# Graph layer: second application as one 512-wide product and a half, summed on VectorE, with the low part of x on GpSimd

### Which function is being tuned?

```python
Xw = X @ Wv + bv
sj = Xw @ aw[:d, 0]
si = Xw @ aw[d:, 0]
e = leaky_relu(sj[:, None, :] + si[:, :, None] + ab[0], 0.2)
alpha = A * exp(e)
T = alpha / (sum(alpha, -1, keepdims=True) + 1e-12)
H = 0; Xk = X
for k in range(3):
    H = H + Xk @ Wk[k] + bk[k]
    Xk = einsum('bij,bjd->bid', T, Xk)
out = layernorm(x + relu(H))
```

### What was edited?

The high and low parts of v stand side by side in one tile. Where the second application made three 256-wide products for each source block, it makes one 512-wide product (al_hi by both parts) and one 256-wide product (al_lo by the high part). The bank then holds two halves: VectorE's new `hidden_part` takes the right half times the reciprocal plus `g0s`, and `hidden` adds the left half times the reciprocal. VectorE's order in the step changes with it, and its `split_x` goes to GpSimd, between the two `mean` calls.

```diff
-                    nc.tensor.matmul(bank, al_hi[u][:, j, cols], v_hi[u][:, j, :], start=j == 0, stop=False)
-                    nc.tensor.matmul(bank, al_hi[u][:, j, cols], v_lo[u][:, j, :], start=False, stop=False)
-                    end = nc.tensor.matmul(bank, al_lo[u][:, j, cols], v_hi[u][:, j, :], start=False,
+                    if j > 0:
+                        nc.tensor.matmul(bank[:, 0:D], al_lo[u][:, j, cols], v_hi_lo[u][:, j, 0:D], start=False,
+                                         stop=False)
+                    end = nc.tensor.matmul(bank, al_hi[u][:, j, cols], v_hi_lo[u][:, j, :], start=j == 0,
                                            stop=j == NB - 1)
+                    if j == 0:
+                        nc.tensor.matmul(bank[:, 0:D], al_lo[u][:, j, cols], v_hi_lo[u][:, j, 0:D], start=False,
+                                         stop=False)
...
+            def hidden_part(g4, u, b, bank=None):
+
+                dve.wait_ge(t2_done, done(g4, b + 1))
+                bank = ps_u[:, b, :] if bank is None else bank
+                nc.vector.scalar_tensor_tensor(h_part[:, b, :], bank[:, D:2 * D], rcp[u][:, b:b + 1],
+                                               g0s[u][:, b, 0:D], ALU.mult, ALU.add).then_inc(part_done, 1)
 
             def hidden(g4, u, b, bank=None):
 
-                dve.wait_ge(t2_done, done(g4, b + 1))
-                bank = ps_u[:, b, 0:D] if bank is None else bank
-                nc.vector.scalar_tensor_tensor(h[:, b, :], bank, rcp[u][:, b:b + 1], g0s[u][:, b, 0:D],
+                dve.wait_ge(part_done, done(g4, b + 1))
+                bank = ps_u[:, b, :] if bank is None else bank
+                nc.vector.scalar_tensor_tensor(h[:, b, :], bank[:, 0:D], rcp[u][:, b:b + 1], h_part[:, b, :],
                                                ALU.mult, ALU.add).then_inc(h_done, 1)
...
                 g2_low(g4 + 4, 1 - u, 3)
+                hidden_part(g4, u, 0)
+                alpha_low(g4 + 4, 1 - u, 0)
                 hidden(g4, u, 0)
                 if prepare:
                     leave_b(g4 + 8, u, 0)
-                alpha_low(g4 + 4, 1 - u, 0)
+                hidden_part(g4, u, 1)
+                alpha_low(g4 + 4, 1 - u, 1)
                 hidden(g4, u, 1)
                 if prepare:
                     leave_b(g4 + 8, u, 1)
-                alpha_low(g4 + 4, 1 - u, 1)
+                hidden_part(g4, u, 2)
+                residual(g4, u, 0, x_loads)
                 hidden(g4, u, 2)
                 if prepare:
                     leave_b(g4 + 8, u, 2)
-                residual(g4, u, 0, x_loads)
+                hidden_part(g4, u, 3)
+                residual(g4, u, 1, x_loads)
                 hidden(g4, u, 3)
                 if prepare:
                     leave_b(g4 + 8, u, 3)
                     turn_si(g4 + 8, u)
-                residual(g4, u, 1, x_loads)
                 residual(g4, u, 2, x_loads)
                 residual(g4, u, 3, x_loads)
-                if split:
-                    split_x(g4 + 12, 1 - u)
...
+            def both(g4, u=0, split=True):
                 mean(g4, 0)
+                if split:
+                    split_x(g4 + 12, 1 - u)
                 mean(g4, 1)
                 norm(g4, 0)
                 norm(g4, 1)
```

### What does the profiler show before the change?

One profiled execution on the slowest core, in us unless ns is written; L12 is line 12 of the kernel. 1 busy time (PEld: TensorE's weight loads), 2 busy tenths in 40 slices (PEclk: granted clock), 3 DMA queues, 4 the chain that ended last, 5 costly groups with the idle time before them and its releaser, 6 DMA issues. The chain is left out here.

```text
span 341.3 us, 7169 instructions
## 1 busy us (share of the span) xinstructions
PE 330.5 (97%) x2344; PEld 310.9 (91%) x2344; DVE 261.0 (76%) x617; ACT 215.8 (63%) x484; POOL 70.5 (21%) x139
## 2 busy tenths in 40 slices
PE   8999999999999999999999999999999999999890
PEld 7898999989999998999999899999989999998890
DVE  2586868969787896978789687878978687795863
ACT  4476248576575856658586665857666585756664
POOL 1202010402223040221304122130312214031232
PEclk9999999999999999999999999999999999999996
DMA  7625341434434244453324436332543524012013
GB/s 261 293 64 245 126 110 59 180 146 153 186 123 148 76 183 147 144 194 111 133 102 179 152 131 208 107 132 100 185 154 123 215 100 143 35 62 94 22 43 125
DMA packets 13181, 46.85 MB, mean 137 GB/s; under 512 B 1773, under 2 KB 3056, under 8 KB 11120
## 3 DMA queue, kind: packets, MB, share of 16 engines
q1 hardware_dynamic: 10464, 38.83, 32.4%
q10 hardware_dynamic: 2704, 7.87, 5.9%
HBM read 38.28 MB, written 8.42 MB: 137 GB/s over the span
## 5 line engine op out<-in xcount | busy, mean ns | idle before, releaser
L381 PE MATMUL ps_u<-g_hi,al_hi 128*128 128x258 f32 x256 | 72.8, 284 | 0.9 <-DVE h L726 0.7
L385 PE MATMUL ps_u<-g_hi,al_lo 128*128 128x258 f32 x256 | 72.2, 282 | 0.0
L383 PE MATMUL ps_u<-g_lo,al_hi 128*128 128x256 f32 x256 | 72.0, 281 | 0.0
L398 PE MATMUL ps_u<-v_hi,al_lo 128*128 128x256 f32 x252 | 71.1, 282 | 0.0
L396 PE MATMUL ps_u<-v_hi,al_hi 128*128 128x256 f32 x252 | 71.0, 282 | 0.0
L397 PE MATMUL ps_u<-v_lo,al_hi 128*128 128x256 f32 x252 | 70.8, 281 | 0.0
L494 ACT ACTIVATE g_hi<-ps_a 128x256 fp32r<-128x256 f32 x64 | 24.6, 384 | 54.7 <-PE ps_a L333 54.5
L688 DVE SCALAR_TENSOR_TENSOR alpha<-alpha,factors,adj_in 128x512 f32<-128x512 f32 x64 | 45.3, 750 | 13.2 <-ACT alpha L515 12.7
L333 PE MATMUL ps_a<-w_hi,xT_lo 128*128 128x512 f32 x128 | 50.8, 397 | 0.0
L331 PE MATMUL ps_a<-w_hi,xT_hi 128*128 128x512 f32 x128 | 50.8, 397 | 0.0
L332 PE MATMUL ps_a<-w_lo,xT_hi 128*128 128x512 f32 x128 | 50.6, 395 | 0.0
(11 more groups left out here) (80 smaller groups left out, 670.8 us busy)
## 6 DMA issues: line engine op xcount, KB each, us to landing
adj_in<-adjT_dram SPq DMA_DIRECT2D x16, 1024.0 KB, 4.8
x_in<-x_dram SPq DMA_DIRECT2D x16, 512.0 KB, 5.3
xT_in<-xT_dram SPq DMA_DIRECT2D x15, 512.0 KB, 6.0
out_dram<-res ACTq DMA_DIRECT2D x14, 512.0 KB, 2.6
si_wide<-si_row SPq DMA_DIRECT2D x14, 256.0 KB, 4.5
w_raw<-Wk_dram SPq DMA_DIRECT2D x3, 256.0 KB, 4.6
xT_in<-xT_dram ACTq DMA_DIRECT2D x2, 256.0 KB, 4.8
out_dram<-res SPq DMA_DIRECT2D x1, 512.0 KB, 2.7
```

The lines of the kernel that those rows point to most:

```text
L381: nc.tensor.matmul(ps_u[:, b, 0:U1], al_hi[u][:, j, cols], g2_hi[u][:, j, :], start=j == 0, stop=False)
L383: nc.tensor.matmul(ps_u[:, b, 0:D], al_hi[u][:, j, cols], g2_lo[u][:, j, :], start=False, stop=False)
L385: end = nc.tensor.matmul(ps_u[:, b, 0:U1], al_lo[u][:, j, cols], g2_hi[u][:, j, :], start=False, stop=j == NB - 1)
L398: end = nc.tensor.matmul(bank, al_lo[u][:, j, cols], v_hi[u][:, j, :], start=False, stop=j == NB - 1)
```

### How fast was the old version?

| | |
|---|---|
| median of 3 runs | 342.56 us (342.24 to 342.60) |
| profiled execution, its span | 342.86 us, 341.3 us |
| TensorE matmul busy | 330.5 us (97%) |
| VectorE busy | 261.0 us (76%) |
| ScalarE busy | 215.8 us (63%) |
| GpSimd busy | 70.5 us (21%) |
| TensorE idle in the view of waits | 1.6 us at the start, 0.7 and 0.2 us once each |
| `hidden` (line 726), mean of one | 0.48 us |
| `alpha_low` (line 694), mean of one | 1.22 us |
| `split_x` on VectorE (line 656), mean of one | 1.23 us |
| the same subtraction on GpSimd (line 281, two early ones) | 2.37 and 2.39 us |

### What happened to the run time?

The changed kernel takes 362.82 us in the median of six executions (359.65 to 365.76), where the kernel before takes 342.58. The forecast was slower, 356 us, with a range up to 361; the median lies 1.8 us above that range. The changed kernel's executions spread by 6 us, those of the kernel before by 3.5 (342.24 to 345.72); the profiled execution of the changed kernel took 359.65 us.

A forecast was written before the change was run, and what follows sets the result against it. TensorE was taken to bound the kernel, a step lasting the 20.0 us of its matmuls. Stalls of about 1.0 us in fourteen steps add 14 us, tail and first step about cancelling: 356 us, range 348 to 361.

The forecast's parts named there:

- The mechanism: Looped step: VectorE's bias additions end after about 2.6 and 5.0 us, while TensorE wants them after 1.9 and 4.0.
- The wide product's gain: Second application: one 512-wide matmul for two 256-wide gives back 1.4 us at most; its 0.09 us a step is inside the stall.
- GpSimd was placed rightly: Subtraction for the low part of x, moved to GpSimd: takes 2.4 us there but ends some 3 us before its use.
- The rival in the forecast: VectorE, without the low part of x, enters the stretch a microsecond earlier; no addition late, 341.3 us; chance of faster 0.08.
- the sum: Whole kernel: fourteen steps' stalls make 14 us, tail and first step about cancel: 356 us.
- the stall: TensorE's wait in each step for the late bias additions ahead of its x products: about 1.0 us a step.
- the tail: After the loop: extra additions on its last chain cost about as much as the first step gives back.
- a looser first step: First step of the loop: looser than the others, gives back about what the tail costs.

### Why the direction was right and the time too short

**The mechanism was right.** The forecast said that VectorE's bias additions would come too late for the third and fourth of TensorE's products of x with W0, whose banks they empty, since `al_lo` (the low part of the next graph's alpha) and the partial sums (`hidden_part`) stood ahead of them. That is the main cause of the loss. After the change TensorE waits for those additions in each looped step but the first (9.0 us in all, none in the kernel before), and from its mark in the first step to that in the last the 13 steps take 274.9 us for 259.8: 15.1 us of the span's 16.8. Two runs show it from both ends: the kernel before with nothing changed but `al_lo` moved ahead of the hidden rows took 348.76 us for 342.42, and the changed kernel with `al_lo` moved back behind the additions took 352.75 for 362.82. In steps, the order costs 0.40 us alone and 0.60 us beside the partial sums. The other 0.5 us come with the partial sums ahead of the additions, and with a later turn of the scores, for which ScalarE waits in 8 steps once the order is put back; no run takes these apart, nor puts back the residual rows that the change moved up.

**The wide product's gain was placed rightly.** Inside the wait it is worth nothing: with the 512-wide product taken apart the step stays at 21.17 us, and TensorE's wait falls by the 0.09 us a step that the forecast gave it (9.0 to 7.7 us in 14 waits).

**GpSimd was placed rightly.** With the low part of x back on VectorE the step is 21.14 us. The rival in the forecast, that this relief would bring VectorE into the stretch earlier, did not come about: VectorE still starts it when ScalarE's exponentials are done, and waits 0.47 us for them as before. After the change it stands idle for 1.84 us ahead of the next step's first `g_lo`, where it stood idle for 1.05 before.

**The step that failed is the sum: the stall and the tail were sized too small.** The forecast had a stall of 1.0 us in each of 14 steps, and a tail that costs about what a looser first step gives back. The middle steps lost 1.13 us (21.11 for 19.98). Counted from the first partial sum, the ends of the two additions were forecast at 2.6 and 5.0 us and came at 2.54 and 4.99. What was left out comes behind the second of them: TensorE's product starts 0.05 us after it, and the next product 0.22 us behind that one instead of 0.12. One step lost 1.5 us, with a second wait of 0.42 us in it. So the 13 steps behind the first lost 15.1 us, where the forecast had 13.

The first step was looser, as forecast: TensorE does not wait in it, and passes its mark at 42.53 us, for 43.05 before. But the tail costs 2.2 us and not the 1.0 that this gives back. Of that 0.8 come before TensorE's last product: its wait ahead of the last graph's first application grew from 0.7 to 2.3 us, behind a partial sum and an `al_lo`. The other 1.4 come behind that product, where the partial sums stand on VectorE's last chain: its last residual row starts 3.25 us after the product's start, for 1.56 before. No run takes these out; with one hidden row of the tail put ahead of the `al_lo`, the wait was 1.3 us, but a second wait followed, and the tail became only 0.2 us shorter. With 0.5 us less at the start, 15.1 in the steps and 2.2 in the tail the span grew by 16.8 us, to a profiled execution of 359.65 us, inside the range but not at 356.

**The rest of the miss is TensorE's pace, for which the forecast had no term.** It is what took the median, 362.82, past the range: it is 3.2 us above the profiled execution. The two executions under 360 us had a mean granted clock of 0.992, the four from 361.09 to 365.76 us one of 0.986. Those four have no trace of their own, but the trace of the kernel with the low part of x back on VectorE, which took 365.23 us at a mean of 0.987, shows two losses. After the tail's 2.3 us of waiting fifteen products ran at about half their pace (granted clock 0.66 from 340 to 345 us), 1.4 us. And the first products started 1.1 us later and kept the half pace some 7 us longer, 4.4 us by the first turn of the scores. The first loss follows a wait that the change lengthened: of the changed kernel and its three variants that wait 2.2 or 2.3 us there, 12 of 18 executions have a mean clock of 0.985 to 0.987; of the kernel before and its variant with `al_lo` ahead, which wait 0.7 us, none of 18 has. The second is likely none of the change's doing, as the kernel before has executions of 345 to 347 us at an unchanged mean clock of 0.993 that fit it; none of them was traced.

### What carries over to other kernels?

When one engine is full and another has time to spare, look at the order of the other's instructions in the stretch where the full engine waits for it: here 0.9 us of slack was all there was, and a 1.14 us instruction moved ahead of the one that empties a bank used it up, while VectorE stood idle for 1.8 us later in the step. Give what frees a buffer its place first, and put new work behind it. Count each end of a loop by its own waits, the chain behind the last product too, and add to each new stop what TensorE loses as it starts again (0.1 us here).

### What did the runs show of the hardware that was not expected?

TensorE's first products run at half pace for a time that differs between executions of like code, and the granted clock does not show it. In the trace of the changed kernel they are 0.22 us apart at 9 us and 0.12 us apart from 12 us on:

```profile
9.20 0.42 PE L361 MATMUL ps_u<-w_lo,xT_hi 128*128 128x258 f32 x1
9.42 0.42 PE L362 MATMUL ps_u<-w_hi,xT_lo 128*128 128x258 f32 x1
...
11.97 0.28 PE L362 MATMUL ps_u<-w_hi,xT_lo 128*128 128x258 f32 x1
12.09 0.28 PE L360 MATMUL ps_u<-w_hi,xT_hi 128*128 128x258 f32 x1
```
```profile
0.00:10.00 10.00, 8.38 (x37) 1.00 0.83 287
10.00:20.00 10.00, 10.00 (x58) 1.00 0.45 187
```

The granted clock reads 1.00, the level of 2.4 GHz, in both stretches. With the low part of x back on VectorE the wide spacing lasted until after 18 us, and with the 512-wide product taken apart only until 9.4 us. In the former trace the first products began 1.1 us later (8.68 for 7.55), behind a load of x that landed later (ScalarE waits 2.6 us for it, for 1.4) and a wait of 0.7 us for a low part of the weights.

The Trainium skill, TensorE: Matmul & The Clock Gate, Part 1, in the section "Wait — 56ns, not 53.3ns?", has products of N columns start N ÷ 1.2 GHz apart while the array is cold; an estimate from that page for 258 columns is 215 ns. The trace agrees, with 0.22 us here and 0.21 in the other trace. The same page, section "Seeing it yourself", calls the trace's clock events unreliable at times on trn2; the 1.00 beside a doubled spacing bears that out.
